# Score stacks of odd heads on partitions 64 to 96, and six maxima groups of 1024 columns, in a fused attention and expert kernel

### What does this kernel compute?

```python
q = apply_rope(q)
k = apply_rope(k)
scores = jnp.einsum('bhqd,bhkd->bhqk', q, k) / np.sqrt(HEAD_DIM)
scores = jnp.where(causal, scores, -jnp.inf)
attn = jax.nn.softmax(scores, axis=-1)
out = jnp.einsum('bhqk,bhkd->bhqd', attn, v).transpose(0, 2, 1, 3).reshape(b, t, D_MODEL)
```

### Which lines change?

The odd heads' stacks move to partitions 64 to 96, so each stack has eight slots, with an even head in the low and an odd head in the high partitions; the stack, row of ones and maximum-row transfers become two each. The scores of the two heads of a unit alternate between the two partition ranges and go to one bank each, 384 columns a head; exponential, mask and weigh read that layout. Instead of twelve groups of maxima of 512 columns, two a unit, there are six of 1024 columns, one a unit: products of even heads go to one bank and those of odd heads to the next, and one reduction reads both. All groups use banks 4 and 5 in the loop; those of the first batch alternate between banks 2 to 3 and 4 to 5.

```diff
+ODD = P // 2
-MAXU = 3 * H // 4
+MAXU = 6
-        qs = sb("qs", [SROWS, STACKS, H, T], F16)
-        ks = sb("ks", [SROWS, STACKS, H, T], F16)
+        qs = sb("qs", [ODD + SROWS, STACKS, H // 2, T], F16)
+        ks = sb("ks", [ODD + SROWS, STACKS, H // 2, T], F16)
-        EX = [PS[:, 2 * n:2 * n + 2, :].rearrange("p a b -> p (a b)") for n in range(2)]
+        EX = [PS[:, 2 * n:2 * n + 2, 0:T + P] for n in range(2)]
+        def group_of(v):
+            half, r = v // 3, v % 3
+            return (4 * half + 2 * r, 1, T) if r < 2 else (4 * half, 0, P)
+        def max_banks(b, v):
+            first = 2 if b == 0 and v % 2 == 0 else 4
+            return PS[:, first:first + 2, :]
...
-                eng.dma_start((qs, ks)[n][DH * c:DH * c + DH, b % STACKS, :, :], parts[:, b % 2, n, part, :]).then_inc(
-                    stack_in[b % 2], 16)
+                for side in range(2):
+                    at = ODD * side + DH * c
+                    eng.dma_start((qs, ks)[n][at:at + DH, b % STACKS, :, :], parts[side::2, b % 2, n, part, :]).then_inc(
+                        stack_in[b % 2], 16)
...
-                        act.activation(probs[:, u % RING, :], EX[u % 2][:, 0:CHUNK],
+                        act.activation(probs[:, u % RING, :].rearrange("p (j c) -> p j c", j=2), EX[u % 2],
...
             wait(pe, exp_ok, n - 1)
-            for j in range(2):
-                pe.matmul(EX[u % 2][:, T * j:T * j + T], ks[:, b % STACKS, 2 * u + j, 0:P],
-                          qs[:, b % STACKS, 2 * u + j, :], start=True, stop=True)
-            for j in range(2):
-                ins = pe.matmul(EX[u % 2][:, 2 * T + P * j:2 * T + P * j + P], ks[:, b % STACKS, 2 * u + j, P:T],
-                                qs[:, b % STACKS, 2 * u + j, P:T], start=True, stop=True)
+            if b == 0 and u == 1:
+                pe.wait_ge(max_ok, MAXU - 1)
+            for first, keys_of in ((0, slice(0, P)), (P, slice(P, T))):
+                for side in range(2):
+                    of = slice(ODD * side, ODD * side + SROWS)
+                    at = slice(0, T) if first == 0 else slice(T, T + P)
+                    ins = pe.matmul(EX[u % 2][:, side, at], ks[of, b % STACKS, u, keys_of], qs[of, b % STACKS, u, first:T],
+                                    start=True, stop=True)
...
-            wait(pe, max_ok, n - 1)
-            bank = PS[:, 4 + v % 2, :]
-            g, r = v // 3, v % 3
-            rows = 4 * DH
-            if r < 2:
-                for j in range(2):
-                    h = 4 * g + 2 * r + j
-                    pe.matmul(bank[:, T * j:T * j + T], qs[0:rows, b % STACKS, h, P:T], ks[0:rows, b % STACKS, h, :],
-                              start=(j == 0), stop=False, skip_group_check=True)
-                ins = pe.matmul(bank.rearrange("p (h k) -> p h k", h=2)[:, :, P:T], identb[:], causal[:, 0:2, :],
-                                start=False, stop=True, skip_group_check=True)
-            else:
...
+            wait(pe, max_ok, n - 1 if b == 0 else n)
+            slot, of_tile, n = group_of(v)
+            first, heads = P * of_tile, 512 // n
+            for m in range(heads):
+                for side in range(2):
+                    of = slice(ODD * side, ODD * side + 4 * DH)
+                    pe.matmul(max_banks(b, v)[:, side, n * m:n * m + n], qs[of, b % STACKS, slot + m, first:first + P],
+                              ks[of, b % STACKS, slot + m, 0:n], start=(m == 0), stop=False, skip_group_check=True)
+            for side in range(2):
+                ins = pe.matmul(max_banks(b, v)[:, side, :].rearrange("p (m k) -> p m k", m=heads)[:, :, n - P:n],
+                                identb[:], causal[:, 0:heads, :], start=False, stop=True, skip_group_check=True)
...
                     if u >= 2 and has(i + 1):
-                        for v in (2 * (u - 2), 2 * (u - 2) + 1):
-                            maxima(pe, i + 1, 1 - par, v)
-                            if not has(i):
-                                keep_warm(1, 3, P)
+                        maxima(pe, i + 1, 1 - par, u - 2)
+                        if not has(i):
+                            keep_warm(1, 6, T)
...
-                dve.tensor_reduce(mx[:, par, 1, 4 * g + 2 * r:4 * g + 2 * r + 2],
-                                  bank.rearrange("p (h k) -> p h k", h=2), AX_X, ALU.max).then_inc(max_ok, 1)
...
+            dve.tensor_reduce(mx[:, par, of_tile, 2 * slot:2 * slot + 2 * heads].rearrange("p (m j) -> p m j", j=2),
+                              max_banks(b, v).rearrange("p j (m k) -> p m j k", m=heads),
+                              AX_X, ALU.max).then_inc(max_ok, 1)
```

More of the change, by code:

```diff
@@ L109, in build @@
         identb = sb("identb", [P, P], BF16)
-        ones16 = sb("ones16", [P, STACKS * H * T // P], F16)
+        ones16 = sb("ones16", [P, STACKS * H // 2 * T // P], F16)
         causal = sb("causal", [P, 4, P], BF16)
@@ L357, in m_row @@
             wait(eng, sc_pe, UNITS * (b - STACKS + 1))
-            eng.dma_start(qs[4 * DH:SROWS, b % STACKS, 8 * half:8 * half + 8, :], mneg[:, half, :]).then_inc(
-                m_in[half], 16)
+            for side in range(2):
+                eng.dma_start(qs[ODD * side + 4 * DH:ODD * side + SROWS, b % STACKS, 4 * half:4 * half + 4, :],
+                              mneg[side::2, half, :]).then_inc(m_in[half], 16)
         def pad(eng, half):
@@ L374, in _ @@
             sp.wait_ge(ones_ok, 1)
-            sp.dma_start(ks[4 * DH:SROWS, :, :, :], ones16[:]).then_inc(ones_in, 16)
+            for side in range(2):
+                sp.dma_start(ks[ODD * side + 4 * DH:ODD * side + SROWS, :, :, :], ones16[:]).then_inc(ones_in, 16)
             sp.wait_ge(soft_ok, 1)
@@ L415, in negate @@
             act.wait_ge(m_pe, 2 * b + half + 1)
-            wait(act, m_in[half], 16 * b)
+            wait(act, m_in[half], 32 * b)
             act.activation(mneg[:, half, :], MISC[0:H // 2, 0:T], ACT.Copy, scale=-1.0).then_inc(m_neg, 1)
@@ L420, in high_half @@
             act.wait_ge(total, b + 1)
-            wait(act, stack_in[b % 2], 128 * (b // 2))
+            wait(act, stack_in[b % 2], 256 * (b // 2))
             act.activation(parts[:, b % 2, n, 0, :], qk[:], ACT.Copy).then_inc(high, 1)
@@ L633, in mask @@
             pool.wait_ge(exp_ok, n + 1)
-            settle(pool, n)
-            for blocks in (p[:, 0:2 * T].rearrange("p (h q) -> p h q", h=2)[:, :, 0:P],
-                           p[:, 2 * T:CHUNK].rearrange("p (h q) -> p h q", h=2)):
+            heads = p.rearrange("p (j c) -> p j c", j=2)
+            for blocks in (heads[:, :, 0:P], heads[:, :, T:T + P]):
                 pool.affine_select(out=blocks, in_=blocks, compare_op=ALU.is_ge, fill=0.0, base=0,
@@ L773, in scores @@
             if u == 0:
-                pe.wait_ge(m_in[0], 16 * (b + 1))
+                pe.wait_ge(m_in[0], 32 * (b + 1))
             if u == 4:
-                pe.wait_ge(m_in[1], 16 * (b + 1))
+                pe.wait_ge(m_in[1], 32 * (b + 1))
             wait(pe, exp_ok, n - 1)
-            for j in range(2):
-                pe.matmul(EX[u % 2][:, T * j:T * j + T], ks[:, b % STACKS, 2 * u + j, 0:P],
-                          qs[:, b % STACKS, 2 * u + j, :], start=True, stop=True)
-            for j in range(2):
-                ins = pe.matmul(EX[u % 2][:, 2 * T + P * j:2 * T + P * j + P], ks[:, b % STACKS, 2 * u + j, P:T],
-                                qs[:, b % STACKS, 2 * u + j, P:T], start=True, stop=True)
+            if b == 0 and u == 1:
[6 more added lines that the diff above has]
+                                    start=True, stop=True)
             ins.then_inc(sc_pe, 1)
@@ L795, in weigh @@
                 out = weighted(b)[:, h // 8]
-                pe.matmul(out, vst[:, par, 0, h, :], probs[:, u % RING, T * j:T * j + T], start=(h % 8 == 0),
+                pe.matmul(out, vst[:, par, 0, h, :], probs[:, u % RING, (T + P) * j:(T + P) * j + T], start=(h % 8 == 0),
                           stop=False, skip_group_check=True)
-                ins = pe.matmul(out[:, P:T], vst[:, par, 1, h, :], probs[:, u % RING, 2 * T + P * j:2 * T + P * j + P],
+                ins = pe.matmul(out[:, P:T], vst[:, par, 1, h, :], probs[:, u % RING, (T + P) * j + T:(T + P) * (j + 1)],
                                 start=False, stop=(h % 8 == 7), skip_group_check=True)
@@ L806, in maxima @@
             if v == 0:
-                pe.wait_ge(stack_in[b % 2], 128 * (b // 2 + 1))
-            wait(pe, max_ok, n - 1)
-            bank = PS[:, 4 + v % 2, :]
-            g, r = v // 3, v % 3
-            rows = 4 * DH
-            if r < 2:
-                for j in range(2):
-                    h = 4 * g + 2 * r + j
-                    pe.matmul(bank[:, T * j:T * j + T], qs[0:rows, b % STACKS, h, P:T], ks[0:rows, b % STACKS, h, :],
-                              start=(j == 0), stop=False, skip_group_check=True)
```

(44 more changed lines are left out.)

### What does the profiler show before the change?

The page is one execution under the profiler, slowest core; times in us unless marked ns, Lnnn a source line. Parts: engine busy times, 40 slices in busy tenths (PEclk is TensorE's granted clock), DMA queues, the critical chain, the costliest instruction groups (busy, mean ns, idle before and its releaser), DMA issues. The chain is left out here.

```text
span 360.7 us, 6541 instructions
## 1 busy us (share of the span) xinstructions
PE 310.6 (86%) x1927; PEld 223.1 (62%) x1944; DVE 211.6 (59%) x597; ACT 122.9 (34%) x290; POOL 163.1 (45%) x342
## 2 busy tenths in 40 slices
PE   1778778899999999999899899999999939688893
PEld 1423365455677667777667667677767813587882
DVE  4867344482555945954964973964756563255551
ACT  1022122404336337337336236234244410233330
POOL 8598142204225227228228317317246462166664
PEclk9989955799999999999999999999999976789998
DMA  8900211420030020020021021021000012323210
GB/s 276 364 1 1 54 52 25 59 34 2 10 48 4 19 41 3 19 41 32 4 49 38 2 49 42 5 50 37 2 0 32 0 59 88 98 69 87 77 52 18
DMA packets 18510, 17.52 MB, mean 49 GB/s; under 512 B 2081, under 2 KB 16417, under 8 KB 18353
## 3 DMA queue, kind: packets, MB, share of 16 engines
q1 hardware_dynamic: 14576, 8.84, 11.9%
q10 hardware_dynamic: 2528, 5.16, 4.2%
q0 software_dynamic: 1376, 3.16, 2.6%
HBM read 8.77 MB, written 4.29 MB: 36 GB/s over the span
## 5 line engine op out<-in xcount | busy, mean ns | idle before, releaser
L637 POOL TENSOR_SCALAR_AFFINE_SELECT arena<-arena 128x256 f32<-128x256 f32 x128 | 50.5, 420 | 119.9 <-ACT arena L515 119.8
L796 PE MATMUL PS<-arena,vst 128*128 128x256 f32 x256 | 80.1, 395 | 1.0 <-POOL arena L637 1.0
L515 ACT ACTIVATE arena<-PS 128x768 f32<-128x768 f32 x64 | 51.8, 810 | 80.3 <-PE PS L782 79.7
L798 PEld LDWEIGHTS PS<-arena,vst 128*128 128x128 f32 x256 | 48.6, 190 | 6.6
L1188 DVE TENSOR_REDUCE mx<-PS 128x2 f32<-128x512 f32 x64 | 42.7, 684 | 16.5 <-PE PS L817 15.9
L798 PE MATMUL PS<-arena,vst 128*128 128x128 f32 x256 | 49.2, 274 | 0.0
L796 PEld LDWEIGHTS PS<-arena,vst 128*128 128x128 f32 x256 | 39.0, 190 | 7.2 <-issue 2.0
L1173 DVE RECIPROCAL iv<-avs 64x128 f32<-64x128 f32 x32 | 30.1, 945 | 16.1 <-ACT avs L534 14.3
L1100 PE MATMUL PS<-second,vst 128*128 x152 | 33.8, 312 | 0.7 <-ACT vst L583 0.7
L930 PE MATMUL PS<-fx,w 128*128 128x512 f32 (+1 forms) x70 | 30.0, 555 | 0.3 <-issue 0.3
L1191 DVE TENSOR_REDUCE mx<-PS 128x4 f32<-128x512 f32 x32 | 22.1, 690 | 13.8 <-remote 13.0
(11 more groups left out here) (204 smaller groups left out, 541.1 us busy)
## 6 DMA issues: line engine op xcount, KB each, us to landing
vst<-sorted_rows SPq DMA_DIRECT2D x19, 128.5 KB, 2.1
qs<-parts SPq DMA_DIRECT2D x32, 64.0 KB
ks<-parts SPq DMA_DIRECT2D x30, 64.0 KB
w<-pack ACTq DMA_DIRECT2D x1, 1040.5 KB, 9.3
X<-x SPq DMA_DIRECT2D x4, 256.0 KB, 8.3
second<-pack ACTq DMA_DIRECT2D x4, 256.0 KB, 10.3
w<-pack ACTq DMA_DIRECT2D x1, 674.0 KB, 7.1
sorted_rows<-blank SPq DMA_DIRECT2D x5, 128.5 KB, 5.2
```

Of the source, the lines that this page charges most:

```text
L515: act.activation(probs[:, u % RING, :], EX[u % 2][:, 0:CHUNK], ACT.Exp, scale=SCALE).then_inc(exp_ok, 1)
L637: pool.affine_select(out=blocks, in_=blocks, compare_op=ALU.is_ge, fill=0.0, base=0, pattern=[[0, 2], [1, P]], channel_multiplier=-1).then ...
L796: pe.matmul(out, vst[:, par, 0, h, :], probs[:, u % RING, T * j:T * j + T], start=(h % 8 == 0), stop=False, skip_group_check=True)
L798: ins = pe.matmul(out[:, P:T], vst[:, par, 1, h, :], probs[:, u % RING, 2 * T + P * j:2 * T + P * j + P], start=False, stop=(h % 8 == 7), ...
```

### How fast was the old version?

| what | before |
|---|---|
| median of three runs | 365.81 us |
| profiled execution: own time, span | 362.54 us, 360.7 us |
| mean granted TensorE clock | 0.936 |
| TensorE (PE) products, share of the span | 310.6 us, 86% |
| TensorE weight loads (PEld) | 223.1 us, 62% |
| VectorE (DVE) | 211.6 us, 59% |
| GpSimd (POOL) | 163.1 us, 45% |
| ScalarE (ACT) | 122.9 us, 34% |

### What did the forecast say?

The prediction took TensorE to bound the batch loop: about 22 us saved in seven batches plus 1 us in the last batch's scores, less 5 us of stalls, leaves about 19 us. Predicted 346 us, range 336 to 358.

### Did it help?

The kernel now needs 4.1% less time.

The changed kernel takes 348.67 us, median of four runs (348.37 to 349.21); the kernel before, in the same rounds, 367.61 us (361.87 to 370.43). The ratio is 0.9585, 95% interval 0.9494 to 0.9676: faster. It counts only runs within 1.5% of their kernel's fastest, two of the four before (361.87 and 365.81 us), so it stands for 15.1 us less, the medians of all runs for 18.9. The profiled execution took 348.86 us (span 347.2 us), against 362.54 us (span 360.7 us) of the one before.

The account below looks back on a forecast made before the run.

Parts of the forecast that it names:

- The mechanism: Batch loop: TensorE is the limit; merged groups of maxima need fewer row changes, and products on disjoint row groups overlap.
- two terms of the sum: Batch loop: TensorE's saving, about 22 us in seven batches plus 1 us in the last, and 5 us given back.
- That a change between few rows and all rows costs 0.1 us: TensorE's maxima: one pair of changes instead of two saves about 0.21 us per new group.
- That products on rows 0 to 31 and 64 to 95 overlap: TensorE's maxima: overlap saves another 0.21 us a group; without it about 358 us.
- The size of the saving: TensorE per batch: about 2.3 us from six groups of maxima, 0.9 us from scores at 0.1 us a unit.
- the forecast's own 0.42 us: TensorE, per new group of maxima: about 0.21 us from fewer row changes and another 0.21 us from overlap.
- What comes back: Batch loop: stalls from reductions and a bunched VectorE, 0.5 to 1 us a batch, 5 us in all.
- The step foreseen first: Maxima share one pair of banks, so each group waits for the reduction before it, about 1.2 us long.
- VectorE, as foreseen: VectorE near 17.7 of 23.5 us a batch, bunched in units with reciprocals and rotations; the rotation's 0.69 us product holds a bank.
- the stack transfers, which have slack: Stack transfers become more but smaller and have a whole batch of slack; no cost was put on them.
- the case of a slower kernel: Reductions and single-buffered banks lock TensorE and VectorE in step, TensorE's clock falls in gaps: about 375 us; slower 0.04.

### Why the forecast of 346 us held, and where its terms missed

The forecast was 19 us less than before, to 346 us; measured were 348.67 us, 18.9 us less by the medians, while the ratio of 0.9585 stands for 15.1 us. The mechanism was right, but two terms of the sum were too small: TensorE's work fell by 29.4 us in the batch loop, not 23 in all, and 17.5 us of it came back, not 5. The loop gained only 11.9 us. That the medians still differ by 19 us is luck: most runs of the kernel before had a lower mean clock than the profiled one.

The loop can be laid out by its length from the first feature product to the last output product, less TensorE's waits in it, less what half clock cost (half of the time at the lower level). The waits include the one just ahead of the last output product (1.9 us, or 1.3 in the second and third kernel). All times in us:

| kernel | loop | waits | lost to the clock | rest: TensorE's work |
|---|---|---|---|---|
| before | 208.2 | 4.8 | 0 | 203.4 |
| before, two groups merged | 202.4 | 6.4 | 0 | 196.0 |
| changed, both heads on the same rows | 203.0 | 8.8 | 0 | 194.2 |
| changed | 196.3 | 17.1 | 5.2 | 174.0 |
| changed, one row transfer | 192.6 | 15.1 | 3.5 | 174.0 |
| changed, rotation first | 194.5 | 16.2 | 3.5 | 174.8 |
| changed, half reductions | 187.4 | 13.8 | 0 | 173.6 |

**The main cause** of the gain is TensorE's work, 29.4 us less in the loop (203.4 to 174.0). About 20 us of it is the overlap of products on disjoint rows: with both heads read from the same 32 or 33 rows and everything else kept, TensorE's work goes back to 194.2 us. The other 9 us come with the merged groups: fewer changes between products of few rows and of 128 rows. Merging alone, in the kernel before, took 7.4 us off its work and brought the time from 368.71 to 361.34 us.

**That a change between few rows and all rows costs 0.1 us** was inferred from start-to-start distances and held: two groups took 0.87 us in place of 1.06 when only the order of the same instructions was changed. The Trainium skill, TensorEngine Tiling (Array Packing), Tiling Modes, says that changing the tiling mode, unlike changing the tile, drains TensorE. The trace agrees in the time, two changes fewer and 0.19 us less; that it is a drain, no run here shows.

**That products on rows 0 to 31 and 64 to 95 overlap** was left as a condition, and held. Four 256-column products of the maxima take 0.33 us to the next start, 0.54 us when all read the same rows. The same section of the Trainium skill, TensorEngine Tiling (Array Packing), says that different tiles can load weights and multiply in parallel; the trace agrees, with the 0.21 us just given.

**The size of the saving** was put too low: 0.1 us a unit for the scores and 23 us in all. The scores, up to the next work, went from 0.44 us (0.43 with both heads on the same rows) to 0.27, some 0.16 us a unit, since the 128-column pair overlaps as well as the 256-column pair. Per batch that is 1.3 us, and the maxima give 2.5 us (0.41 for each of four groups, 0.43 for each of two), 3.8 us instead of the 3.2 assumed. Part of this is a slip: six groups at the forecast's own 0.42 us are 2.5 us, and it added up 2.3. Seven such batches and the last batch's scores make 27.9 us; where the other 1.5 us of the 29.4 come from is open.

**What comes back** was put far too low: 5 us. It is 12.3 us of new waits and 5.2 us of half clock. The step foreseen first, that each group of maxima waits for the reduction before it, cost only 0.8 us. Three other things make most of it:

- VectorE, as foreseen: its busy time in the loop stayed (133.3 and 133.1 us) while TensorE's work shrank. One reduction of 1.22 us a unit beside reciprocals and the expert choice makes the rotation late (VectorE's product for the rotary embedding, which holds the bank that TensorE needs next). TensorE waits 6.0 us for it in five batches, up to 1.83 us at a time, against 1.6 us in the kernel before. With only half of the columns reduced, the wait was 4.0 us and the loop 8.9 us shorter, 5.2 us of that by the clock. Moving the rotation ahead of the reciprocals only moved the wait to the reductions (0.8 to 6.4 us), so it is a lack of time and not the place in the order.
- ScalarE, which the forecast passed over: it spoke of the stack transfers, which have slack, and not of the row of maxima, whose second transfer is issued by ScalarE ahead of copies that TensorE needs. Two issues take 1.22 us. The wait for the copy of the latents is new (3.6 us), and it stays at 3.4 us when the products do not overlap, so it does not come from the faster TensorE. With one transfer for both partition ranges it falls to 1.6 us, the loop by 3.7 us and the time from 348.67 to 342.48 us; the part of that outside the loop was not explained.
- The granted clock. The forecast had its fall only in the case of a slower kernel. In the loop it fell from 2.4 to 1.2 GHz twice, each time at a wait of TensorE of 1.83 us for the rotation, for about 10.5 us in all. With the rotation moved ahead it fell at the two waits of 1.70 us for the reductions instead. With halved reductions the two longest waits ahead of the last output product were 1.62 and 1.49 us, and the loop kept 1.00.

Smaller waits, for GpSimd's mask (1.5 us more than before) and for ScalarE's copy of the features (1.5 us), were not taken apart.

So in the profiled executions the loop gained 11.9 us, not 19. The medians differ by 18.9 us, as the profiled execution of the kernel before (362.54 us) is one of its shortest. Of seven more executions, spans went from 362.7 us at a mean clock of 0.933 to 368.1 us at 0.923. Their median, 367.0 us at 0.923, has 2 x 0.077 x 367.0 = 56.5 us at half clock, against 2 x 0.064 x 360.7 = 46.2 us in the profile: 10.3 us more at half speed, so 5 us more time. In which stage these runs lose it was not profiled. In two other kernels, the merged groups in the old layout and the same rows in the new one, the first batch's maxima ran almost wholly at half clock (mean clock 0.51 and 0.55 in the 12 and 9 us up to the loop's start).

### What carries over to other kernels?

Products of few rows (32 or 33 here) can be put in two partition ranges and two banks and alternated, and products with the same number of rows kept together: here this took 29.4 us of TensorE's work out of 203. Then the neighbours need a look before the gain is counted, since waits that were hidden can come to light (in the loop TensorE's waits went from 4.8 to 17.1 us): sum what VectorE has in the heaviest units and not on average, and ask of every transfer that is doubled which engine issues it and what stands behind it. In a loop at full clock a wait can cost more than itself: here two waits of 1.83 us went with 10.5 us at half clock, 5.2 us lost.

### What was not expected of the hardware?

- Issuing a transfer of a few rows held ScalarE about 0.6 us (0.64 us for one, 1.22 us for two). A single one took 8 rows from neighbouring partitions to two distant partitions, in 0.52 us of ScalarE.
- 128-column products on disjoint rows overlap as well: eight of them and the two causal products behind them take 0.87 us, 1.09 us on the same rows.
- One reduction over two banks, 1024 columns, takes 1.22 us, little less than the 1.29 us of two over 512.
